# Fewer row transfers inside the attention, ties ordered on GpSimd, gate products behind the slot tiles, and result loads split by a barrier

## The chip, the cores and the metric

The kernel runs on one core of a Trainium2 chip. The metric is the device time of one execution in microseconds (us); the figure of a kernel is the median of its runs.

## What is computed

Two layers of a gated cross-attention decoder on x of shape (32, 64, 128), that is 2048 tokens of 128 channels, in float32:

```python
x = x + tanh(g_xattn[0]) * attention(layernorm(x), ctx, ctx, mask, Wq..Wo)   # 16 heads of 8
x = x + tanh(g_ffn[0])   * moe(layernorm(x), ...)                            # below
x = x + tanh(g_xattn[1]) * mlstm(layernorm(x), ctx, ctx, ...)                # 4 heads of 32
x = x + tanh(g_ffn[1])   * bitlinear_conv_ffn(layernorm(x), ...)             # 128 -> 512 -> 128

def moe(xf):                                  # 8 experts, 2 chosen for each token
    shared = gelu(xf @ Wfc_s + bfc_s) @ Wproj_s + bproj_s
    probs = softmax(xf @ Wr)
    topk_p, topk_i = top_k(probs, 2);  topk_p /= sum(topk_p)
    routed = sum over experts e of (gelu(xf @ Wfc[e] + bfc[e]) @ Wproj[e] + bproj[e]) * gate[:, e]
    return shared + routed
```

## The kernel before, in words

Each engine has its own list of instructions, written out by hand; engines meet only at semaphores, so the order of the work on an engine is the order in the code. Tokens lie in 16 tiles of 128 (T = 16), or 8 steps of two tiles (U = 8). There are three stages, each a block of the code, with a barrier of all engines between them (`clear_semaphores`, L89): every engine first drains, then GpSimd clears the stage's semaphores, then all go on.

**Attention (L281).** A loop of steps: TensorE makes scores and products, ScalarE the exponentials, VectorE maxima, subtractions and the residual (`norm1`, L822). GpSimd normalises each step's two tiles for the experts (`rstd1`, `apply1`, L428 and L436, into x2n); TensorE turns them (`transpose_x2`, L611) and multiplies with the router matrix (`router`, L620); VectorE copies the logits (`logits`, L868). The turning of step u waits until the logits of step u-1 are copied. For chunks of tiles (CHUNKS: tiles 0 to 5, 6 to 11, 12 to 15) VectorE ranks the experts (`compare_experts`, `rank_experts`, L115 and L126; ties go to the earlier expert), counts, and computes for each token and each of its two experts a row in a slot table in DRAM (`placed`, L901). GpSimd then writes the tokens there with indirect transfers, one for each tile and choice, 32 in all (`scatter_rows`, L170). SCATTERED says how many follow each of the last four steps of GpSimd's loop (L483): 3, 4, 4 and 2, so 13 in the attention; the other 11 of the first two chunks open GpSimd's list in the next stage, and the 8 of the last chunk follow them.

**Experts (L991).** TensorE runs the shared expert over four blocks of 512 tokens (`up`, `down`, L1127 and L1134; `down(2)` waits until VectorE has taken block 0 out of its bank, L1338). Beside it VectorE ranks the last chunk, builds the table of 39 slot tiles (NS), prepares weights of the later stage, and computes the gate values of the tokens (L1341 to L1348) and the sums of the later gates (L1350). These last need an exponential on ScalarE (L1114) and 16 small products on TensorE (`gate_mm`, L1167 to L1172), which stand ahead of the slot tiles on their engines. SP waits for all 32 scatters (L1058) and loads the 39 slot tiles in groups that end at CUTS. Then the slot tiles run as a pipeline: TensorE turns the rows (L1179), VectorE copies them and the weights of the tile's expert (`weights_of`, L1358, three tiles ahead), TensorE multiplies up (L1186), ScalarE applies gelu, TensorE multiplies down (L1196), VectorE adds the bias (`result`, L1368) and GpSimd scatters the result rows to tokens_y (L1100). When all have landed SP loads them back in eight transfers, two for each group of four tiles (L1064 to L1069), and the stage ends.

**Cell and feed-forward (L1429).** VectorE adds the results (`combine`, L2018, each for two tiles, waiting for its group's two loads) and normalises groups of four tiles (`normalised`, L2032); TensorE turns them, ScalarE copies them, GpSimd makes four masked copies of each group's 512 tokens (`queries`, L1534, groups 0 to 3), which the scores of the cell need. The chain then goes through `decays_scores`, `weighted_values`, GpSimd's powers and `deltas`, to the quantised feed-forward (`up`, L1876).

Of the kernel before, what the change touches and what calls it, by code (L numbers as in the profile page):

```python
# [34 lines left out]
SCATTERED = (0, 3, 7, 11, 13)  # L35
# [89 lines left out]

def rank_experts(dve, one, b, r):  # L126

    better, tie = rank_scratch(b, r)
    shape = [P, r.stop - r.start, E, E]
# [151 lines left out]
def attention(nc, b):  # L281
# [10 lines left out]
    with ExitStack() as ctx:  # L292
        def sb(name, shape, dt=F32):
# [7 lines left out]
         s.mv1, s.ve1, s.rs1, s.xn1, s.x2_mm, s.x2_copy, s.lg_mm, s.lg_copy, s.earlier, s.cleared_from, s.bias_mm, s.to_mm, s.to_steps, s.route, s.chosen, s.count_mm, s.counted, s.placed) = semaphores(nc, b, "att", """  # L301
# [3 lines left out]
            x2_mm x2_copy lg_mm lg_copy earlier cleared_from bias_mm to_mm to_steps route chosen count_mm counted placed""")  # L305
# [89 lines left out]
        def _(pool):  # L395
# [78 lines left out]
            add_bias(2)  # L474
            for u in range(U):
# [323 lines left out]
        def _(dve):  # L799
# [126 lines left out]
            for step in range(U + 3):  # L926
# [26 lines left out]
                if step == U:  # L953
                    dve.wait_ge(s.lg_copy, 6)
                    compare_experts(dve, route, b, slice(CHUNKS[1], CHUNKS[2]))
                    rank_experts(dve, route, b, slice(CHUNKS[1], CHUNKS[2]))
                if now:
                    subtract_max(step, 0)
                if step == 1:
# [26 lines left out]
def tokens_results(b):  # L986

    return b.xT2[:, :].rearrange("p (t d) -> p t d", d=D), b.x2n[:, :, 0:D]


def experts(nc, b):  # L991
# [9 lines left out]
    with ExitStack() as ctx:  # L1001
# [47 lines left out]
        def _(sp):  # L1049
# [15 lines left out]
            yd = b.tokens_y.rearrange("(t p k) d -> k p t d", p=P, k=2)  # L1065
# [38 lines left out]
        def _(act):  # L1104
# [8 lines left out]
            act.wait_ge(s.dif, 1)  # L1113
            act.activation(ex[:, :, :], dif[:, :, :], ACT.Exp).then_inc(s.ex, 1)  # L1114

            for j in range(NS):
# [6 lines left out]
                mm.then_inc(s.s_gelu, 1)  # L1123

        @block.tensor
        def _(pe):
# [40 lines left out]
            pe.wait_ge(s.prep, 1)  # L1167
            pe.wait_ge(s.tile_no, 2)
            for t in range(T):
                mm = pe.matmul(bank[5][:, 2 * H1 * t:2 * H1 * (t + 1)], b.ctxT[:, P * t:P * t + P],  # L1170
                               wkv[:, :, :].rearrange("p i h -> p (i h)"), start=True, stop=True)
            mm.then_inc(s.gate_mm, 1)  # L1172

# [36 lines left out]

        @block.vector
        def _(dve):
            one = in_turn(dve, s.route)
            compare_experts(dve, one, b, LAST)
            rank_experts(dve, one, b, LAST)
# [118 lines left out]
            for i in range(NBLK):  # L1334
                dve.wait_ge(s.dn_mm, i + 1)
                dve.wait_ge(s.upd, i + 1)
                flat = X[:, TB * i:TB * i + TB, :].rearrange("p t d -> p (t d)")
                dve.scalar_tensor_tensor(flat, bank[6 + i % 2][:, :], tg[:, 2:3], flat, ALU.mult, ALU.add).then_inc(s.upd, 1)  # L1338
            mean_values()

            dve.wait_ge(s.ex, 1)  # L1341
            one(dve.tensor_scalar(second[:, :, :], rank[:, :, :], 1.0, 1.0, ALU.is_equal, ALU.mult))
            one(dve.tensor_tensor(second[:, :, :], second[:, :, :], ex[:, :, :], ALU.mult))
            one(dve.tensor_reduce(ex2[:, :], second[:, :, :], AX_X, ALU.add))
            one(dve.tensor_scalar_add(gate[:, 0, :], ex2[:, :], 1.0))
            one(dve.reciprocal(gate[:, 0, :], gate[:, 0, :]))
            one(dve.tensor_scalar_mul(gate[:, 0, :], gate[:, 0, :], tg[:, 2:3]))
            dve.tensor_tensor(gate[:, 1, :], gate[:, 0, :], ex2[:, :], ALU.mult)  # L1348

            dve.wait_ge(s.gate_mm, 1)  # L1350
            dve.tensor_tensor(b.gates_ctx[:, :, :, :], bank[5][:, 0:T * 2 * H1].rearrange("p (t i h) -> p t i h", t=T, i=2),
                              b.gate_bias[:, :, :].unsqueeze(1).to_broadcast([P, T, 2, H1]), ALU.add)


# [3 lines left out]
            def weights_of(j, e):  # L1358
                ge(dve, s.s_dn, j - 2)
                ge(dve, s.y, j - 2)  # L1360
                dve.tensor_scalar_mul(w_now[:, j % 3, :], w_all[:, bass.ds(e, 1), :].rearrange("p a n -> p (a n)"), 1.0).then_inc(s.w_copy, 1)  # L1361

# [11 lines left out]
            dve.wait_ge(s.tile_no, 2)  # L1374
# [943 lines left out]
```

## Time and profile before

| | |
|---|---|
| median of 3 runs | 383.02 us (382.94 to 383.24) |
| the profiled execution | 380.4 us; its span, first to last instruction, 378.7 us |
| TensorE (PE) | 309.3 us busy, 82% |
| VectorE (DVE) | 265.4 us busy, 70% |
| ScalarE (ACT) | 187.8 us busy, 50% |
| GpSimd (POOL) | 197.4 us busy, 52% |
| mean granted TensorE clock | 0.919 of full speed |

The busiest engine has 18% of idle time, and the shares are means over three stages, so they say little about a change that moves work between stages. All instants here are us from the start of the span. In the rows, PE is a matmul, PEld a weight load, a POOL row is what GpSimd did, and SPq is the queue of transfers that SP issues. A row of a timeline has the start, the time it took, the engine, the line, and in brackets how long the engine had been idle and what ended that. A DRAIN is the instruction with which an engine waits for its own work ahead of a barrier.

### The profile page before, as it was taken

The numbers are of one execution on the slowest core, as the hardware profiler recorded it, in microseconds if no ns is written. First come the engines' busy times: TensorE is split into PE (matmuls) and PEld (weight loads), VectorE is DVE, ScalarE is ACT, GpSimd is POOL, SyncE is SP. The second block draws the span as 40 slices with busy tenths as digits, with TensorE's granted clock in tenths as the row PEclk, the third lists the DMA queues.
The fourth block names the chain that finished last, engine by engine and source line by source line (L and its number), as shares of the span: only waits on it lengthen the run. The fifth ranks groups of instructions, "written<-read, shape, count | busy, mean of one in ns | idle before, by whom it ended". The sixth has DMA issues, their size and how long they took to land. (4 is left out here: it accounts for less than half of the span.)

```text
span 378.7 us, 8796 instructions
## 1 busy us (share of the span) xinstructions
PE 309.3 (82%) x2906; PEld 225.4 (60%) x2906; DVE 265.4 (70%) x821; ACT 187.8 (50%) x479; POOL 197.4 (52%) x239
## 2 busy tenths in 40 slices
PE   1769999788639969799999999136498999999985
PEld 1547787566326668798888999135266344454342
DVE  4457988989525945588888885077648996866843
ACT  1468888686124420454554655031166466573332
POOL 4596576148857781044454555218989834322400
PEclk9989999999968987699999999855589999999999
DMA  4999200001101312233101000340000000000102
GB/s 118 215 333 269 76 2 3 2 10 38 38 14 56 108 42 61 59 90 86 54 26 35 28 29 31 90 134 0 1 2 0 3 1 2 1 29 2 29 0 57
DMA packets 35319, 20.57 MB, mean 54 GB/s; under 512 B 9490, under 2 KB 32954, under 8 KB 35274
## 3 DMA queue, kind: packets, MB, share of 16 engines
q1 hardware_dynamic: 32570, 15.57, 16.5%
q0 software_dynamic: 2272, 4.24, 3.5%
q8 instruction: 24, 0.39, 0.4%
q10 hardware_dynamic: 432, 0.20, 0.2%
q14 instruction: 21, 0.17, 0.1%
HBM read 14.12 MB, written 6.33 MB: 54 GB/s over the span
## 5 line engine op out<-in xcount | busy, mean ns | idle before, releaser
L1100 POOL DMA_INDIRECT tokens_y<-xs,to_i x39 | 40.2, 1031 | 56.4 <-DVE xs L1372 53.0
L1121 ACT ACTIVATE hs<-bank,w_now 128x128 f32<-128x128 f32 x156 | 44.6, 368 | 39.2 <-PE bank L1186 37.2
L1186 PE MATMUL bank<-xsT,w_now 128*128 128x128 f32 x312 | 45.6, 291 | 6.3 <-DVE xsT L1366 6.1
L1186 PEld LDWEIGHTS bank<-xsT,w_now 128*128 128x128 f32 x312 | 39.5, 198 | 11.1 <-DVE xsT L1366 10.6
L1886 PE MATMUL bank<-f_w1T,f_xs 128*64 128x512 f32 x192 | 44.7, 600 | 0.4 <-ACT f_xs L1668 0.3
L1196 PE MATMUL bank<-w_now,hs 128*128 128x128 f32 x312 | 41.4, 276 | 0.3 <-ACT hs L1121 0.3
L174 POOL DMA_INDIRECT slots_x<-x2n,slot_i x32 | 32.5, 1015 | 14.3 <-issue 8.7
L1196 PEld LDWEIGHTS bank<-w_now,hs 128*128 128x128 f32 x312 | 38.2, 193 | 0.5 <-ACT hs L1121 0.5
L1361 DVE TENSOR_SCALAR w_now<-w_all 128x1156 f32 x39 | 29.7, 763 | 8.4 <-DVE xs L1372 7.7
L1537 POOL TENSOR_SCALAR w_all<-w_all,dim_head 128x512 f32<-128x512 f32 x16 | 25.8, 1627 | 3.2 <-ACT w_all L1629 3.2
L1681 ACT ACTIVATE f_hs<-bank 128x512 f32<-128x512 f32 x16 | 9.6, 598 | 34.1 <-PE bank L1888 31.2
L836 DVE TENSOR_REDUCE smx<-bank 128x8 f32<-128x512 f32 x32 | 21.2, 684 | 6.7 <-PE bank L695 6.5
L1886 PEld LDWEIGHTS bank<-f_w1T,f_xs 128*64 128x64 f32 x192 | 12.9, 136 | 20.1 <-issue 18.8
L529 ACT ACTIVATE pt<-bank 128x512 f32<-128x512 f32 x32 | 18.9, 596 | 10.7 <-PE bank L710 10.5
L710 PE MATMUL bank<-ident,pr 128*128 128x128 f32 x128 | 20.0, 281 | 3.5 <-ACT ctxT L500 2.9
L524 ACT ACTIVATE pr<-pr 128x512 f32<-128x512 f32 x32 | 20.0, 626 | 4.3 <-DVE pr L841 4.3
L841 DVE TENSOR_TENSOR pr<-bank,smx 128x512 f32<-128x512 f32 x32 | 21.3, 683 | 0.5 <-DVE x2n L167 0.2
L1139 PE MATMUL bank<-w_all,h 128*128 128x128 f32 x128 | 16.6, 294 | 3.3 <-DVE X L1338 3.3
L1139 PEld LDWEIGHTS bank<-w_all,h 128*128 128x128 f32 x128 | 16.2, 209 | 4.6 <-issue 4.6
L710 PEld LDWEIGHTS bank<-ident,pr 128*128 128x128 f32 x128 | 14.2, 144 | 5.5 <-issue 3.2
L1131 PE MATMUL bank<-xT,w_all 128*128 128x512 f32 x26 | 14.4, 710 | 3.7 <-PEq L93 3.7
L1544 POOL TENSOR_TENSOR m_scaled<-m_hv,row 128x256 f32<-128x256 f32 x8 | 6.1, 758 | 21.0 <-ACT m_hv L1656 21.0
(304 smaller groups left out, 708.8 us busy)
## 6 DMA issues: line engine op xcount, KB each, us to landing
xs<-slots_x SPq DMA_DIRECT2D x39, 65.0 KB, 1.9
w_all<-in_L_ffn_Wfc SPq DMA_DIRECT2D x8, 256.0 KB, 5.8
w_all<-in_L_ffn_Wproj SPq DMA_DIRECT2D x8, 256.0 KB, 5.5
X<-in_x SPq DMA_DIRECT2D x4, 256.0 KB, 4.4
ctx_tok<-in_ctx SPq DMA_DIRECT2D x4, 256.0 KB, 5.0
xT<-tokens_y SPq DMA_DIRECT2D x4, 256.0 KB, 4.6
x2n<-tokens_y SPq DMA_DIRECT2D x4, 256.0 KB, 5.3
out_x<-X SPq DMA_DIRECT2D x3, 256.0 KB, 2.3
```

Of the source, the lines that this page charges most:

```text
L174: pool.indirect_dma_start(b.slots_x, bass.IndirectOffsetOnAxis(ap=b.slot_i[:, t, k:k + 1], axis=0), b.x2n[:, t, :], None).then_inc(b.scatt ...
L710: mm = pe.transpose(bank[2 + r % 2][:, P * bi:P * bi + P], pr[:, u % 2, r, bi, :], ident[:, :])
L836: dve.tensor_reduce(smx[:, r, :], bank[4 + r][:, :].rearrange("p (i k) -> p i k", k=S), AX_X, ALU.max).then_inc(s.smax, 1)
L841: dve.tensor_tensor(pr[:, u % 2, r, :, :].rearrange("p b (a k) -> p (b a) k", k=S), bank[4 + r][:, :].rearrange("p (i k) -> p i k", k=S), ...
L1100: pool.indirect_dma_start(b.tokens_y, bass.IndirectOffsetOnAxis(ap=to_i[:, j:j + 1], axis=0), xs[:, j, 0:D], None, bounds_check=2 * TOK - ...
L1121: mm = act.activation(hs[:, j % 2, c, :], bank[2 + j % 2][:, P * c:P * c + P], ACT.Gelu_apprx_tanh, bias=w_now[:, j % 3, W_B + c:W_B + c + 1])
L1139: mm = pe.matmul(bank[6 + i % 2][:, D * t:D * t + D], h[:, i % 2, c, P * t:P * t + P], w_all[:, E, W_DN + D * c:W_DN + D * c + D], start=c ...
L1186: mm = pe.matmul(bank[2 + j % 2][:, P * c:P * c + P], w_now[:, j % 3, W_UP + P * c:W_UP + P * c + P], xsT[:, j % 3, :], start=True, stop=True)
L1196: mm = pe.matmul(bank[6 + j % 2][:, 0:D], hs[:, j % 2, c, :], w_now[:, j % 3, W_DN + D * c:W_DN + D * c + D], start=c == 0, stop=c == NC - 1)
L1361: dve.tensor_scalar_mul(w_now[:, j % 3, :], w_all[:, bass.ds(e, 1), :].rearrange("p a n -> p (a n)"), 1.0).then_inc(s.w_copy, 1)
L1537: pool.tensor_scalar_mul(qm[:, h, r], xT[:, r], b.dim_head[:, h:h + 1]).then_inc(s.qm, 1)
L1886: pe.matmul(bank[4 + t % 2][S * b2:S * b2 + S, :], xs[:, 2 * t + b2, tap:tap + S], w1T[:, tap, :], start=tap == 0, stop=False)
```

## The change

1. **Transfers in the attention.** SCATTERED becomes (0, 4, 8): four scatters after step 4 and four after step 5 of GpSimd's loop, none after steps 6 and 7. The other 16 of the first two chunks open GpSimd's list in the experts.
2. **Ties on GpSimd.** The two elementwise operations of `rank_experts` that order ties become `order_ties`. For the first chunk they run on GpSimd, in its loop at u = 3, ahead of `add_bias(7)`; VectorE's comparison moves forward within step 5, and VectorE waits for GpSimd before the ranking sum. The other chunks keep them on VectorE.
3. **Gate values and gate products behind the slot tiles**, on ScalarE, TensorE and VectorE. VectorE copies the first three tiles' weights ahead of the shared expert's results, and `mean_values` stands ahead of the last of these.
4. **Result loads.** Group 0 is loaded at the end of the experts, groups 1 to 3 (six of eight loads) at the start of the next stage.
5. **Cell.** The masked copies of groups 0 and 1 move from GpSimd to ScalarE (`early_queries`), right behind the copies that they read; `normalised(0)` stands ahead of `combine(3)`.

```diff
-SCATTERED = (0, 3, 7, 11, 13)
+SCATTERED = (0, 4, 8)
...
-def rank_experts(dve, one, b, r):
+def order_ties(eng, one, b, r):
     better, tie = rank_scratch(b, r)
     shape = [P, r.stop - r.start, E, E]
-    one(dve.tensor_tensor(tie, tie, b.earlier[:, :, :].unsqueeze(1).to_broadcast(shape), ALU.mult))
-    one(dve.tensor_tensor(better, better, tie, ALU.add))
+    one(eng.tensor_tensor(tie, tie, b.earlier[:, :, :].unsqueeze(1).to_broadcast(shape), ALU.mult))
+    one(eng.tensor_tensor(better, better, tie, ALU.add))
+
+def rank_experts(dve, one, b, r):
+    better, tie = rank_scratch(b, r)
     one(dve.tensor_reduce(b.rank[:, r, :], better, AX_X, ALU.add))
...
# attention, GpSimd, loop over u
-                if 4 <= u:
-                    pool.wait_ge(s.placed, 1 if u < 7 else 2)
+                if u == 3:
+                    pool.wait_ge(s.compared, 1)
+                    order_ties(pool, rank_turn, b, slice(CHUNKS[0], CHUNKS[1]))
+                if 4 <= u < 6:
+                    pool.wait_ge(s.placed, 1)
                     scatter_rows(pool, b, SCATTERED[u - 4], SCATTERED[u - 3])
...
# attention, VectorE, loop over step
                 if now:
                     subtract_max(step, 0)
+                if step == 5:
+                    dve.wait_ge(s.lg_copy, 3)
+                    compare_experts(dve, route, b, slice(CHUNKS[0], CHUNKS[1]))
+                    dve.nop().then_inc(s.compared, 1)
...
                 if step == 5:
-                    dve.wait_ge(s.lg_copy, 3)
-                    compare_experts(dve, route, b, slice(CHUNKS[0], CHUNKS[1]))
+                    dve.wait_ge(s.ties, 2)
                     rank_experts(dve, route, b, slice(CHUNKS[0], CHUNKS[1]))
                     chosen(0)
...
+def load_results(sp, b, g):
+    yd = b.tokens_y.rearrange("(t p k) d -> k p t d", p=P, k=2)
+    r = slice(4 * g, 4 * g + 4)
+    for k, to in enumerate(tokens_results(b)):
+        sp.dma_start(to[:, r, :], yd[k][:, r, :]).then_inc(b.back_in[g], 16)
...
# experts, SP
-            for g in range(4):
-                r = slice(4 * g, 4 * g + 4)
-                for k, to in enumerate(tokens_results(b)):
-                    sp.dma_start(to[:, r, :], yd[k][:, r, :]).then_inc(b.back_in[g], 16)
+            load_results(sp, b, 0)
# experts, GpSimd
-            scatter_rows(pool, b, SCATTERED[4], 2 * CHUNKS[2])
+            scatter_rows(pool, b, SCATTERED[2], 2 * CHUNKS[2])
# experts, ScalarE: moved from ahead of the slot tiles to behind them
+            act.wait_ge(s.dif, 1)
+            act.activation(ex[:, :, :], dif[:, :, :], ACT.Exp).then_inc(s.ex, 1)
# experts, TensorE: moved in the same way
+            pe.wait_ge(s.prep, 1)
+            pe.wait_ge(s.tile_no, 2)
+            for t in range(T):
+                mm = pe.matmul(bank[5][:, 2 * H1 * t:2 * H1 * (t + 1)], b.ctxT[:, P * t:P * t + P],
+                               wkv[:, :, :].rearrange("p i h -> p (i h)"), start=True, stop=True)
+            mm.then_inc(s.gate_mm, 1)
# experts, VectorE: the gate values (L1341 to L1352) moved in the same way, and this order ahead of the slot tiles:
             for j in range(3):
                 weights_of(j, expert_of(j))
             e = expert_of(3)
+            for i in range(NBLK):
+                if i == NBLK - 1:
+                    mean_values()
+                dve.wait_ge(s.dn_mm, i + 1)
+                dve.wait_ge(s.upd, i + 1)
+                flat = X[:, TB * i:TB * i + TB, :].rearrange("p t d -> p (t d)")
+                dve.scalar_tensor_tensor(flat, bank[6 + i % 2][:, :], tg[:, 2:3], flat, ALU.mult, ALU.add).then_inc(s.upd, 1)
...
# cell, SP, ahead of its other work
+            for g in range(1, 4):
+                load_results(sp, b, g)
# cell, GpSimd: queries(0, 0) to queries(1, 3) removed
# cell, ScalarE, behind x_transposed(0) and x_transposed(1)
+            def early_queries(g):
+                r = slice(BLK * g, BLK * g + BLK)
+                act.wait_ge(s.xT_copy, g + 1)
+                for h in range(H1):
+                    act.activation(qm[:, h, r], xT[:, r], ACT.Copy, scale=b.dim_head[:, h:h + 1]).then_inc(s.qm_early, 1)
...
# cell, VectorE
             combine(2)
+            normalised(0)
             combine(3)
-            normalised(0)
```

## Rows read from the trace of the kernel before

**Rows 1.** Windows view: stretch, PE PEld DVE ACT POOL busy (count), granted clock, DMA share, GB/s.

```profile
150.00:160.00 10.00, 6.74 (x41) 6.34 (x41) 4.99 (x15) 3.72 (x10) 0.00 (x0) 0.61 0.26 62
```

**Rows 2.** Timeline of VectorE and GpSimd around step 5 of the attention.

```profile
70.75 0.56 DVE L130 TENSOR_TENSOR tie<-tie,earlier 128x384 f32<-128x384 f32 x1
...
66.79 0.74 POOL L426 TENSOR_TENSOR X<-X,bo_bc 128x256 f32<-128x256 f32 x1
75.37 0.23 POOL L432 TENSOR_SCALAR ve<-mv 128x2 f32<-128x2 f32 x1 [7.83 <-DVE mv L832]
```

**Rows 3.** Timeline of the attention's end, GpSimd, TensorE and VectorE.

```profile
83.11 1.23 POOL L174 DMA_INDIRECT slots_x<-x2n,slot_i  x1 [5.01 <-DVEq L904]
...
101.84 0.17 DVE L871 COPY lg<-bank 128x16 f32<-128x16 f32 x1 [0.99 <-PE bank L627]
...
104.14 1.59 POOL L440 TENSOR_SCALAR x2n<-X,mv,rs 128x128 f32<-128x128 f32 x2
105.78 0.44 PE L617 MATMUL bank<-ident,x2n 128*128 128x128 f32 x2 [3.98 <-POOL x2n L440]
...
107.80 0.18 DVE L871 COPY lg<-bank 128x16 f32<-128x16 f32 x1 [1.11 <-PE bank L627]
```

**Rows 4.** Line view of both stage ends, GpSimd: duration ns min/median/max, first and last start.

```profile
L292 POOLq DRAIN  x1: 6153/6153/6153, 104.1 to 104.1; - x1
L1001 POOLq DRAIN  x1: 5997/5997/5997, 239.4 to 239.4; - x1
```

**Rows 5.** Timeline of the experts' first part, GpSimd, VectorE and SP's queue.

```profile
112.11 1.06 POOL L174 DMA_INDIRECT slots_x<-x2n,slot_i  x1 [0.49 <-POOL ones L1074]
...
133.93 1.52 POOL L174 DMA_INDIRECT slots_x<-x2n,slot_i  x1 [0.30 <-issue]
134.10 1.23 DVE L1268 COPY pick<-row_tile 128x2048 f32<-128x2048 f32 x1
...
135.75 0.96 POOL L174 DMA_INDIRECT slots_x<-x2n,slot_i  x1 [0.30 <-issue]
...
139.10 43.58 SPq L1062 DMA_DIRECT2D xs<-slots_x  x39
```

**Rows 6.** Timeline to the first slot tiles, TensorE and VectorE.

```profile
136.26 9.01 PE L1139 MATMUL bank<-w_all,h 128*128 128x128 f32 x64 [3.29 <-DVE X L1338]
...
151.32 2.26 DVE L1361 TENSOR_SCALAR w_now<-w_all 128x1156 f32 x3 [0.76 <-issue]
...
153.84 2.08 PE L1186 MATMUL bank<-xsT,w_now 128*128 128x128 f32 x8 [3.26 <-DVE xsT L1366]
...
158.65 0.27 PE L1179 MATMUL bank<-ident,xs 128*128 128x128 f32 x1
```

**Rows 7.** The page's transfers (KB, us to landing), and the tile view of tokens_y.

```profile
xs<-slots_x SPq DMA_DIRECT2D x39, 65.0 KB, 1.9
...
DMA to landing us min/median/max: 2.9/5.1/5.8
```

**Rows 8.** Timeline of the experts' end, VectorE and SP's queue.

```profile
238.53 0.29 DVE L1372 TENSOR_TENSOR xs<-bank,w_now 128x128 f32<-128x128 f32 x1 [1.21 <-PE bank L1196]
...
241.80 0.39 SPq L1069 DMA_DIRECT2D xT<-tokens_y  x1
...
246.37 1.26 SPq L1069 DMA_DIRECT2D x2n<-tokens_y  x1
...
248.91 0.61 DVE L2021 SCALAR_TENSOR_TENSOR X<-xT,gate,X 128x128 f32<-128x128 f32 x2
```

**Rows 9.** Timeline of the cell's first part, all engines.

```profile
258.48 13.10 POOL L1537 TENSOR_SCALAR w_all<-w_all,dim_head 128x512 f32<-128x512 f32 x8 [1.47 <-ACT w_all L1629]
...
260.81 0.60 ACT L1629 ACTIVATE w_all<-bank 128x512 f32<-128x512 f32 x1 [2.44 <-PE bank L1806]
...
272.39 1.12 PE L1853 MATMUL bank<-w_all,ctxT 128*64 128x256 f32 x4
272.93 1.11 DVE L2037 TENSOR_SCALAR m_xn<-X,m_mv,m_rs 128x128 f32<-128x128 f32 x4 [1.86 <-POOL m_rs L1532]
```

More of the change, by code:

```diff
@@ L123, in compare_experts @@
     one(dve.tensor_tensor(tie, other, this, ALU.is_equal))
+def order_ties(eng, one, b, r):
+    better, tie = rank_scratch(b, r)
+    shape = [P, r.stop - r.start, E, E]
+    one(eng.tensor_tensor(tie, tie, b.earlier[:, :, :].unsqueeze(1).to_broadcast(shape), ALU.mult))
+    one(eng.tensor_tensor(better, better, tie, ALU.add))
 def rank_experts(dve, one, b, r):
     better, tie = rank_scratch(b, r)
-    shape = [P, r.stop - r.start, E, E]
-    one(dve.tensor_tensor(tie, tie, b.earlier[:, :, :].unsqueeze(1).to_broadcast(shape), ALU.mult))
-    one(dve.tensor_tensor(better, better, tie, ALU.add))
     one(dve.tensor_reduce(b.rank[:, r, :], better, AX_X, ALU.add))
@@ L300, in attention @@
          s.v_mm, s.v_copy, s.pt_mm, s.pt_copy, s.den_mm, s.den_ln, s.den_inv, s.pv_mm, s.at_done, s.wo_mm, s.res_x, s.st1,
-         s.mv1, s.ve1, s.rs1, s.xn1, s.x2_mm, s.x2_copy, s.lg_mm, s.lg_copy, s.earlier, s.cleared_from, s.bias_mm, s.to_mm, s.to_steps, s.route, s.chosen, s.count_mm, s.counted, s.placed) = semaphores(nc, b, "att", """
+         s.mv1, s.ve1, s.rs1, s.xn1, s.x2_mm, s.x2_copy, s.lg_mm, s.lg_copy, s.earlier, s.cleared_from, s.bias_mm, s.compared, s.ties, s.to_mm, s.to_steps, s.route, s.chosen, s.count_mm, s.counted, s.placed) = semaphores(nc, b, "att", """
             wqkv_in wo_in cols_in rows_in gates_in mask_in wr_in consts picks tg_done wT_mm wT_copy ctxT_mm
@@ L304, in attention @@
             smax ssub sexp v_mm v_copy pt_mm pt_copy den_mm den_ln den_inv pv_mm at_done wo_mm res_x st1 mv1 ve1 rs1 xn1
-            x2_mm x2_copy lg_mm lg_copy earlier cleared_from bias_mm to_mm to_steps route chosen count_mm counted placed""")
+            x2_mm x2_copy lg_mm lg_copy earlier cleared_from bias_mm compared ties to_mm to_steps route chosen count_mm counted placed""")
         x_in = semaphores(nc, b, "att", "x_in0 x_in1 x_in2 x_in3")
@@ L474, in _ @@
             add_bias(2)
+            rank_turn = in_turn(pool, s.ties)
             for u in range(U):
@@ L955, in _ @@
                     compare_experts(dve, route, b, slice(CHUNKS[1], CHUNKS[2]))
+                    order_ties(dve, route, b, slice(CHUNKS[1], CHUNKS[2]))
                     rank_experts(dve, route, b, slice(CHUNKS[1], CHUNKS[2]))
@@ L1164, in _ @@
             pe.matmul(bank[4][:, 0:2], b.ones[:, :], b.w_sum[:, :], start=True, stop=True).then_inc(s.total_mm, 1)
[L1167 to L1172, printed above, removed]
             def transpose_slots(j):
@@ L1214, in _ @@
             compare_experts(dve, one, b, LAST)
+            order_ties(dve, one, b, LAST)
             rank_experts(dve, one, b, LAST)
@@ L1333, in _ @@
             prepare_gates()
[L1334 to L1352, printed above, removed]
             def expert_of(j):
@@ L1361, in weights_of @@
                 dve.tensor_scalar_mul(w_now[:, j % 3, :], w_all[:, bass.ds(e, 1), :].rearrange("p a n -> p (a n)"), 1.0).then_inc(s.w_copy, 1)
+            dve.wait_ge(s.tile_no, 2)
+            dve.wait_ge(b.experts_in, 16 * (2 * E + 1))
+            dve.wait_ge(b.bias_done, 1)
+            for j in range(3):
+                weights_of(j, expert_of(j))
+            e = expert_of(3)
+            for i in range(NBLK):
[5 more added lines that the diff above has]
+                dve.scalar_tensor_tensor(flat, bank[6 + i % 2][:, :], tg[:, 2:3], flat, ALU.mult, ALU.add).then_inc(s.upd, 1)
             def slots_transposed(j):
@@ L1372, in result @@
                 dve.tensor_tensor(xs[:, j, 0:D], bank[6 + j % 2][:, 0:D], w_now[:, j % 3, W_BP:W_BP + D], ALU.add).then_inc(s.y, 1)
-            dve.wait_ge(s.tile_no, 2)
-            dve.wait_ge(b.experts_in, 16 * (2 * E + 1))
-            dve.wait_ge(b.bias_done, 1)
-            for j in range(3):
-                weights_of(j, expert_of(j))
-            e = expert_of(3)
             slots_transposed(0)
@@ L1426, in _ @@
                     e = expert_of(j + 4)
+            dve.wait_ge(s.ex, 1)
+            one(dve.tensor_scalar(second[:, :, :], rank[:, :, :], 1.0, 1.0, ALU.is_equal, ALU.mult))
+            one(dve.tensor_tensor(second[:, :, :], second[:, :, :], ex[:, :, :], ALU.mult))
+            one(dve.tensor_reduce(ex2[:, :], second[:, :, :], AX_X, ALU.add))
+            one(dve.tensor_scalar_add(gate[:, 0, :], ex2[:, :], 1.0))
+            one(dve.reciprocal(gate[:, 0, :], gate[:, 0, :]))
+            one(dve.tensor_scalar_mul(gate[:, 0, :], gate[:, 0, :], tg[:, 2:3]))
+            dve.tensor_tensor(gate[:, 1, :], gate[:, 0, :], ex2[:, :], ALU.mult)
+            dve.wait_ge(s.gate_mm, 1)
+            dve.tensor_tensor(b.gates_ctx[:, :, :, :], bank[5][:, 0:T * 2 * H1].rearrange("p (t i h) -> p t i h", t=T, i=2),
+                              b.gate_bias[:, :, :].unsqueeze(1).to_broadcast([P, T, 2, H1]), ALU.add)
 def cell_and_feed_forward(nc, b):
@@ L1440, in cell_and_feed_forward @@
     NOLARGER = 1.0e18
+    EARLY = 2
     with ExitStack() as ctx:
@@ L1693, in _ @@
             x_transposed(0)
+            early_queries(0)
             x_transposed(1)
+            early_queries(1)
             log_forget(0)
@@ L1838, in decays_scores @@
                 pe.wait_ge(s.rows_A, t // UG + 1)
-                pe.wait_ge(s.qm, H1 * (t // G) + H1)
+                if t // G < EARLY:
+                    pe.wait_ge(s.qm_early, H1 * (t // G) + H1)
+                else:
+                    pe.wait_ge(s.qm, H1 * (t // G - EARLY) + H1)
                 ge(pe, s.decay, t - 1)
```

15 lines of the change are left out of this document (2 added, 13 removed).

## The prediction, made before the changed kernel ran

> **What bounds the kernel now.** The chain that ended last reaches back only to the third stage's start, since a barrier ends each stage. So I read stage by stage: the timeline at each barrier for the engine that came last, then that engine's list backwards.
>
> *Attention's end.* GpSimd is last. Its normalisation of the last two tiles stands behind 11 scatters; TensorE waits 3.98 us for it and turns the rows at 105.78, the last logits are copied at 107.98 [rows 3]. Two scatters follow, and GpSimd's drain ends at 104.1 + 6.15 = 110.25 [rows 4]. The next stage's first scatter starts 1.86 later [rows 3 to 5].
>
> *Front of the experts.* The slot tiles could be loaded from 139.10, behind the last scatter [rows 5], so the first three are there by 139.1 + 2 x 1.12 + 1.9 = 143.2 (43.58 for 39 is 1.12 each) [rows 5, 7]. But the first up product runs at 153.84 [rows 6]: TensorE does the shared expert and the gate products first, and VectorE the shared results, the gate values and then the first weights. The first tiles run at the lower of the two clock levels, 1.2 GHz: 8 products in 2.08 us, granted clock 0.61 in 150 to 160 [rows 1, 6]. So the transfers are not the bound here, TensorE's and VectorE's lists are.
>
> *Experts' end.* The last result is made at 238.82. SP then waits for the last scatter and issues eight loads, 241.80 to 247.63; VectorE goes on at 248.91, 1.28 after SP [rows 8]. GpSimd's drain was over at 245.4 [rows 4].
>
> *Cell.* GpSimd's eight masked copies take 13.10, and the two small operations that VectorE's next normalisation needs stand behind them: VectorE idles 1.86 [rows 9]. From there the chain goes to GpSimd's next four copies and on to a part where TensorE is nearly always busy, so what is gained at these copies should reach the end.
>
> **The change part by part.**
>
> *1. Attention, -6.0.* VectorE loses two operations of 0.56 with their hand-over, 1.15 in step 5 [rows 2]. They go to GpSimd, where 256 columns cost 0.74, so 384 cost about 1.1 each, 2.2 together; GpSimd had 7.83 idle there, and VectorE has about 4 us of its step's work between comparison and ranking sum, so I cost them at nothing; if that cover failed, 1.15 would be lost again. Queued behind GpSimd's new wait is only a bias addition that is wanted four steps later. VectorE and TensorE alternate here, so I let the 1.15 reach the first scatter: 81.96 for 83.11 [rows 3]. From there to the last normalised tile GpSimd had 105.73 - 83.11 = 22.62 with 11 scatters among it; it now has 8. A scatter is 0.96 and a gap of 0.30, 1.26 [rows 5]. So 22.62 - 3 x 1.26 = 18.84, ending at 100.8. The turning of these tiles must wait for the logits of the step before, copied at 102.02 in the old run, and the path to them (GpSimd's tiles of step 6, then TensorE's list) is the same within 0.1: one scatter more after step 4, against the 1.15. Then 2.2 as before (105.78 to 107.98): 104.25. VectorE and TensorE now come last instead of GpSimd, and the barrier's gate moves from 110.25 to 104.25. Bounds: if GpSimd's drain takes its 6.15 whatever lies ahead of it, counted from 1.6 before the last normalisation's end as now (104.1 against 105.73), it ends at 100.8 - 1.6 + 6.15 = 105.35, 1.1 worse; nothing is gained below 104.25, since TensorE's list sets it. I take 104.25: both drains of the trace had transfers just ahead of them, and here five us of other work lie between.
>
> *2. Scatters in the experts, +0.35 +1.0.* They start 6.0 earlier and are 24 instead of 19: 5 x 1.26 = 6.3 more. So the last ends 0.35 later than before: the transfers that left the attention fill all that was gained. The three weight copies (2.26 [rows 6]) now run beside them. A scatter beside a 1.23 copy took 1.52 instead of 0.96, 0.56 more [rows 5]; at that ratio 2.26 of copies cost 1.03. Bounds 0 and 2.26. The trace shows these copies only behind the scatters, so I take the ratio.
>
> The Trainium skill (SBUF — State Buffer, section SBUF: two separate sides) says that VectorE and GpSimd share a port pair under an exclusive lock, and that a GpSimd transfer's descriptors wait for the end of a VectorE copy that holds it. The scatter of 1.52 agrees in kind; by the whole length of the copies this sum would be 1.2 us longer.
>
> *3. First slot tiles, -9.6.* The loads start 1.35 later, at 140.45. Tile 3 needs the second group, which ends with the 7th load: 140.45 + 6 x 1.12 + 1.9 = 149.1 [rows 5, 7]. Group 0 is there at 144.6; from the first up product, 0.8 later, to tile 3 it was 4.81 at the low clock [rows 6], about 4 at the high one: 149.4 at most. TensorE turns tile 3 at 149.1 instead of 158.65. The other branch: VectorE's preparation ended at 135.33 [rows 5], now 6.0 earlier, 129.3; weights 0.76 + 2.26, block 0's result 0.7: 133.0; TensorE's last two blocks 9.0 [rows 6]: 142.0. It is covered by 2.6. If these blocks ran at the low clock throughout, by up to 14.6, they would end at 147.6 and cost 3. The loop's pace, about 2 us a tile, is slower than the loads' 1.12, so the later groups are there in time. The removed exponential cost nothing here: its table change lay in ScalarE's idle time.
>
> *4. Experts' end, -2.2 +0.2.* Counted from the last result. SP issues two loads and is done at about 242.7. Behind the slot tiles stand now 16 gate products on TensorE (under 5 us, from the 238.5 at which it ended: 243.3), a table change and exponential on ScalarE beside the last tile, and nine small operations on VectorE, 2 us, beside TensorE's; so VectorE ends near 243.6. GpSimd's drain ended at 245.4 [rows 4], and I see no reason why it should be shorter: it is late next. The gate moves from 247.63 to 245.4. Bounds: with no drain 243.6, but VectorE's first operation needs group 0, issued until 242.7 and landing at least 2.9 later [rows 7], so no more than -3.4. The six loads start behind the barrier; group 1 is wanted after two `combine`s, about 3.4 after the stage's start, and the first pair of the old run landed in about that: 0.2 lost. Bound: with the 5.8 of the slowest [rows 7], about 3.
>
> *5. Cell, -1.2.* GpSimd's 13.10 leave the chain; ScalarE takes them in idle time: it copies 512 columns in 0.60 and stood idle 2.44 ahead of its second copy, which four of 0.60 fill, and it waits longer still behind it, while TensorE and VectorE make the gates' inputs [rows 9]. VectorE's 1.86 idle goes. Late next is TensorE: the scores ahead of the next turning end at 273.51, so from that alone only 0.6 is gained [rows 9]; some operations that ran beside GpSimd's copies get shorter and bring the scores forward. Between 0.6 and 1.86 I take 1.2. `normalised(0)` forward gives ScalarE its start 1.6 earlier, off the chain.
>
> Sum: -9.6 (parts 1 to 3 together) - 2.0 - 1.2 = -12.8. The profiled execution took 380.4, 1.7 of it outside the span, and the median is 2.6 above it; I take the 2.6 as unchanged: 367.6 profiled, **370.2** median.
>
> **The rivals.**
>
> *A. The front moves less.* GpSimd's drain ends the attention (+1.1), the ties come late (+1.15), or TensorE, idle longer ahead of its last two blocks, runs them at the low clock (+3). For: in the old run the clock is low after each long idle stretch. Against: TensorE has no new long wait but this one. All: 375.4.
>
> *B. The copies lock the scatters out for their whole length*, +1.2: 371.4. The one stretched scatter says half [rows 5]. It is the rule of the Trainium skill named in part 2.
>
> *C. Six late loads.* If groups 1 to 3 land like the slowest, VectorE waits 3 and what part 4 gave is gone: 373.2. Against: the old loads followed one another without a gap and kept ahead of VectorE.
>
> *D. Slower: the slot loop runs at the low clock.* Place: TensorE between 145 and 230. Price: two blocks of 8 products a tile, 2.08 instead of half that, so 2.1 a tile. It decides from 12.8 / 2.1 = 6 more tiles at 1.2 GHz than before; 12 tiles give 383.0 + 12.4 = 395. For: the loop now starts sooner after a wait. Against: in the old run it started after a longer one and the clock was high again from the third tile on, and the loop's TensorE is nearly always busy.
>
> *E. More than forecast*: no drain (-1.2), no lock (-1.0), TensorE at the high clock early in the cell (-1.5): 366.5 and under.
>
> **How the numbers follow.** Forecast with its bounds, 366.5 to 373: 0.56. A 0.15, B 0.10, C 0.09, E 0.05, D 0.05. The range takes in E's terms and all of A but its end: 365.8 to 375.5. 0.2% (0.8 us) is about what a measurement of this kernel tells from no change. A, B, C and E are all faster: 0.93; slower is D, 0.05; 0.02 between, where several prices meet.
>
> **What would show it.** Right: the last logits of the attention near 104.3, the first scatter of the experts near 106, 24 of them until 138, loads from 140.5, tile 3 turned near 149; the experts' gate set by GpSimd's drain; no GpSimd copies ahead of `normalised(2)`. Wrong: GpSimd's drain of the attention ending after the last logits; scatters over 1.4 apart; a granted clock of 0.5 beyond the third tile; VectorE waiting at `combine(2)`; idle time of TensorE ahead of the feed-forward as long as before.

## The result, and the profile after the change

The changed kernel takes **369.97 us** in the median of four runs (367.48 to 372.27), beside 382.98 for the kernel before: a ratio of 0.967, 95% interval 0.960 to 0.974. Forecast were 370.2 and 365.8 to 375.5. On another chip the same two gave 368.11 (six runs) and 381.52, ratio 0.965 (0.961 to 0.969); 0.966 to 0.972 had been expected of that repeat. That the median fits to 0.2 is partly chance: several terms of the sum are off, in both directions.

The profiled execution took 369.12 us, span 367.4. Its instants are read against the forecast in this table. "Repeat" is the profile of the changed kernel on the other chip (367.17, span 365.4).

| us from the start of the span | before | forecast | changed | repeat |
|---|---|---|---|---|
| first row transfer of the attention | 83.11 | 81.96 | 83.23 | 81.89 |
| first row transfer of the experts | 112.11 | 106.1 | 107.19 | 105.84 |
| last one starts | 135.75 | 137.1 | 138.18 | 136.77 |
| first slot load | 139.10 | 140.45 | 141.49 | 139.88 |
| slot tile 3 turned | 158.65 | 149.1 | 150.75 | 149.18 |
| first `combine` of the cell | 248.91 | 237.1 | 238.64 | 236.87 |
| first up product of the feed-forward | 293.40 | 280.6 | 281.92 | 280.12 |
| span | 378.7 | 365.9 | 367.4 | 365.4 |

The repeat follows the forecast within 0.6 all the way; the first profile is 1.0 to 1.7 later than the forecast from its first row on. That lag arises in the first 20 us, in work that the change doesn't touch. TensorE there in the timeline, first of the kernel before, then of the changed one (start, time, engine, line):

```profile
16.75 1.17 PE L695 MATMUL bank<-k,q 32*128 32x128 f32 x32
```

```profile
17.27 2.09 PE L704 MATMUL bank<-k,q 32*128 32x128 f32 x32
```

The same 32 score products take nearly twice as long, though the granted clock reads 1.00 for that stretch in both; in the repeat they take 1.2 again. So traces are compared below from the first row transfer of the attention on ("A").

The attention of the changed kernel, GpSimd, TensorE and VectorE; it answers to [rows 2, 3]:

```profile
68.73 1.01 POOL L130 TENSOR_TENSOR tie<-tie,earlier 128x384 f32<-128x384 f32 x1 [0.20 <-DVEq L972]
69.82 1.01 POOL L131 TENSOR_TENSOR better<-better,tie 128x384 f32<-128x384 f32 x1
...
73.04 0.69 DVE L850 TENSOR_TENSOR pr<-bank,smx 128x512 f32<-128x512 f32 x1 [0.21 <-DVE chosen L142]
75.49 0.23 POOL L437 TENSOR_SCALAR ve<-mv 128x2 f32<-128x2 f32 x1 [3.85 <-DVE mv L841]
...
100.21 1.64 POOL L445 TENSOR_SCALAR x2n<-X,mv,rs 128x128 f32<-128x128 f32 x2
...
105.08 0.17 DVE L880 COPY lg<-bank 128x16 f32<-128x16 f32 x1 [0.70 <-PE bank L636]
```

GpSimd orders the ties within its old wait (3.85 of it is left), and the last normalisation is done at 101.85, so the last logits no longer wait for it. The drains of both stage ends, by lines (duration in ns; first and last start), to be read against [rows 4]:

```profile
L297 POOLq DRAIN  x1: 2448/2448/2448, 100.2 to 100.2; - x1
L297 DVEq DRAIN  x1: 211/211/211, 105.1 to 105.1; - x1
```

```profile
L1022 POOLq DRAIN  x1: 6406/6406/6406, 231.1 to 231.1; - x1
L1022 DVEq DRAIN  x1: 306/306/306, 233.8 to 233.8; - x1
L1022 SPq DRAIN  x1: 122/122/122, 234.4 to 234.4; - x1
```

In the attention GpSimd's drain ends at 102.6 and VectorE sets the gate at 105.3. At the end of the experts it ends at 237.5, 3.0 behind the last of the others.

The front of the experts, all engines (against [rows 5, 6]), and the stretch behind it in windows (columns as in [rows 1]):

```profile
107.19 1.19 POOL L179 DMA_INDIRECT slots_x<-x2n,slot_i  x1 [0.51 <-POOL ones L1091]
...
128.38 2.33 DVE L1358 TENSOR_SCALAR w_now<-w_all 128x1156 f32 x3 [1.06 <-issue]
129.01 1.08 POOL L179 DMA_INDIRECT slots_x<-x2n,slot_i  x1 [0.31 <-issue]
130.39 1.15 POOL L179 DMA_INDIRECT slots_x<-x2n,slot_i  x1 [0.30 <-issue]
131.57 9.17 PE L1156 MATMUL bank<-w_all,h 128*128 128x128 f32 x64 [6.25 <-DVE X L1372]
138.18 0.96 POOL L179 DMA_INDIRECT slots_x<-x2n,slot_i  x1 [0.30 <-issue]
145.62 0.66 PE L1189 MATMUL bank<-ident,xs 128*128 128x128 f32 x2 [4.75 <-DMA xs<-slots_x]
146.45 2.08 PE L1196 MATMUL bank<-xsT,w_now 128*128 128x128 f32 x8 [0.17 <-DVE xsT L1377]
...
150.75 0.27 PE L1189 MATMUL bank<-ident,xs 128*128 128x128 f32 x1
```

```profile
142.00:152.00 10.00, 6.22 (x39) 5.70 (x40) 2.19 (x9) 2.33 (x9) 4.18 (x4) 0.83 0.26 60
152.00:162.00 10.00, 10.00 (x89) 9.63 (x88) 8.04 (x22) 5.81 (x21) 5.13 (x5) 1.00 0.33 86
```

TensorE now waits 4.75 for the slot loads; before, the loads waited for TensorE and VectorE. Behind the first tiles the loop runs at the full clock, as in the kernel before.

The experts' end and the cell (against [rows 8, 9]):

```profile
233.88 0.51 SPq L1009 DMA_DIRECT2D x2n<-tokens_y  x1
238.39 0.36 SPq L1009 DMA_DIRECT2D xT<-tokens_y  x1
...
238.64 0.61 DVE L2045 SCALAR_TENSOR_TENSOR X<-xT,gate,X 128x128 f32<-128x128 f32 x2
...
242.69 0.61 DVE L2045 SCALAR_TENSOR_TENSOR X<-xT,gate,X 128x128 f32<-128x128 f32 x2 [0.66 <-DMA x2n<-tokens_y]
...
260.33 1.11 DVE L2061 TENSOR_SCALAR m_xn<-X,m_mv,m_rs 128x128 f32<-128x128 f32 x4
```

VectorE's wait of 1.86 ahead of `normalised(2)` is gone; a wait of 0.66 for a late load has come at the third `combine`.

### The profile page after: what moved, and what is told of

It is laid out like the page before. It is cut to its first block and busy times, and to the rows that moved or that the text cites. A ratio compares the mean times of both kernels' runs of the same rounds, so it can differ in the third digit from the quotient of the medians.

```text
span 367.4 us, 8796 instructions
## 1 busy us (share of the span) xinstructions
PE 305.7 (83%) x2906; PEld 222.9 (61%) x2906; DVE 262.6 (71%) x819; ACT 191.1 (52%) x486; POOL 187.5 (51%) x233
## 5 line engine op out<-in xcount | busy, mean ns | idle before, releaser
L1377 DVE COPY xsT<-bank 128x128 f32<-128x128 f32 x39 | 11.3, 292 | 8.3 <-PE bank L1189 6.7
L1572 POOL TENSOR_TENSOR m_inv<-m_w,half_c 128x8 f32<-128x8 f32 x8 | 13.5, 1688 | 5.6 <-DVE m_w L2139 5.6
```

## The experiments

### Which part moved the front

The theory was that parts 1 and 3 are substitutes: the slot loop starts at the later of two branches, transfers with loads or TensorE with VectorE. Undone were the transfers, the order, and both; in a fourth run the ties went back to VectorE.

```diff
# e1_13_scatters
-SCATTERED = (0, 4, 8)
+SCATTERED = (0, 3, 7, 11, 13)
-                if 4 <= u < 6:
-                    pool.wait_ge(s.placed, 1)
+                if 4 <= u:
+                    pool.wait_ge(s.placed, 1 if u < 7 else 2)
...
-            scatter_rows(pool, b, SCATTERED[2], 2 * CHUNKS[2])
+            scatter_rows(pool, b, SCATTERED[4], 2 * CHUNKS[2])
# e2_old_order: ScalarE; TensorE's gate products and VectorE's list likewise
+            act.wait_ge(s.dif, 1)
+            act.activation(ex[:, :, :], dif[:, :, :], ACT.Exp).then_inc(s.ex, 1)
             for j in range(NS):
...
# e4_ties_dve
-                    dve.wait_ge(s.ties, 2)
+                    dve.wait_ge(s.lg_copy, 3)
+                    compare_experts(dve, route, b, slice(CHUNKS[0], CHUNKS[1]))
+                    order_ties(dve, route, b, slice(CHUNKS[0], CHUNKS[1]))
```

> The changed kernel with the old schedule of row transfers in the attention: 13 there (3, 4, 4, 2), 19 in the experts; all else as changed. Theory (parts 1 and 3 are substitutes: the slot loop starts at the later of two branches, the transfers with the slot loads, and TensorE's shared expert, and each part shortens one of them): the attention's gate goes back from 105.3 to about 110.4, set by GpSimd's drain, but with five transfers fewer behind it the last one starts near 136, 2 earlier than in the changed kernel, so the slot loads can start near 139. TensorE's last two shared blocks move from 131.6 to about 136.7 and end near 146, which is where the first slot tile is turned now (145.6). Tile 3 turned at about 151.2 instead of 150.75, and 370.4 in all, within 1 of the changed kernel. Rival (the sum as it was written, attention 6.0 on the path): 5 to 6 slower, near 375.5.

> The changed kernel with part 3 undone: exponential, gate products and gate values ahead of the slot tiles again, first weights behind them; the eight transfers stay. Theory (substitutes): VectorE's block result 0 comes 2.3 earlier (no weights ahead of it), TensorE's last two shared blocks run 129.3 to 138.4, and the first up product follows 8.6 behind them as in the kernel before: 147.0 instead of 146.45, tile 3 near 151.5. The slot loads (from about 141.2) are hidden. The gate values at the end of the experts cost nothing in the changed kernel, as GpSimd's drain ends 3 later than they do. 370.5 to 371.5 in all. Rival (gate work on the path by its own length, 3.6 of products and 4 of VectorE's list): 4 to 8 slower, 374 to 378.

> The changed kernel with the old 13 transfers in the attention and the old order ahead of the slot tiles, ties on GpSimd, result loads and cell as changed. Theory (substitutes): now both branches are long again: tile 3 turned near 158.7 as in the kernel before, 8 later than changed, so 378 in all, much more than the two single undoings add up to (1 to 2). Rival (the two parts add up): the sum of what the two single undoings cost.

> The changed kernel with the ties of the first chunk back on VectorE, at their old place behind the subtraction. Theory (step 5 of the attention alternates between VectorE and TensorE, and the two operations of 0.56 lie in it): the step from the third logits to the next subtraction takes 7.7 instead of 6.4, so first scatter, gate, last scatter, slot loads and end are all 1.15 to 1.3 later: 371.2. Rival (VectorE has slack in that step): 370.0, and the step keeps its 6.4.

| | ratio to before (95%) | first slot load, from A | tile 3 turned, from A |
|---|---|---|---|
| kernel before | 1 | 55.99 | 75.54 |
| changed (repeat) | 0.965 (0.961 to 0.969) | 57.99 | 67.29 |
| e1: 13 transfers | 0.973 (0.969 to 0.977) | 55.63 | 70.53 |
| e2: old order | 0.981 (0.977 to 0.985) | 57.43 | 72.68 |
| e3: both | 0.984 (0.981 to 0.987) | 55.96 | 74.23 |
| e4: ties on VectorE | 0.974 (0.971 to 0.978) | 59.92 | 68.70 |

The picture of two branches holds: e1's loads start 2.4 earlier than the repeat's, as they should with five transfers fewer, and tile 3 is nevertheless 3.2 later, since now TensorE's list comes last. The sizes expected of substitutes fell: the single undoings cost 3.2 and 5.4, both together 6.9, far from 0.5, 0.8 and 8; by the ratios they cost 3.2, 6.3 and 7.3 us. Two things were missing from that sum. In e1 (TensorE and VectorE):

```profile
110.97 7.16 PE L1148 MATMUL bank<-xT,w_all 128*128 128x512 f32 x10 [3.63 <-PEq L93]
...
118.34 0.19 DVE L1240 TENSOR_TENSOR slot<-bank,base 128x32 f32<-128x32 f32 x1 [3.72 <-PE bank L1168]
139.40 9.37 PE L1156 MATMUL bank<-w_all,h 128*128 128x128 f32 x64 [7.00 <-DVE X L1372]
148.75 0.42 PE L1189 MATMUL bank<-ident,xs 128*128 128x128 f32 x2
```

The ten shared products behind the barrier take 7.16, and 4.53 in both profiles of the changed kernel. VectorE waits for them, and its whole list comes 2.6 later: 136.7 was expected for TensorE's last two blocks, 139.40 was measured. In the three traces with 13 transfers (before, e1, e3) TensorE waits 3.4 to 3.7 ahead of these products and they take 6.5 to 7.3; behind the wait of 1.47 that the others have they take 4.53 in four traces and 6.2 to 7.3 in seven. So it isn't shown whether the longer wait or the single execution made e1's 2.6. With eight transfers and the new order the same delay is covered (tile 3 at 67.13 from A in e8 and e9); with 13 it isn't. In e2 (VectorE and TensorE, and GpSimd's memset):

```profile
141.76 1.95 DVE L1291 TENSOR_SCALAR v_sum<-v_sum 128x64 f32<-128x64 f32 x1
...
140.04 3.62 POOL L1108 MEMSET v<- 128x4224 f32 x1
...
146.59 2.26 DVE L1378 TENSOR_SCALAR w_now<-w_all 128x1156 f32 x3 [0.76 <-issue]
149.11 2.07 PE L1202 MATMUL bank<-xsT,w_now 128*128 128x128 f32 x8 [4.85 <-DVE xsT L1384]
```

Here everything on VectorE's list lies between the last shared block and the first tile: 10.4 instead of the 8.6 taken from the kernel before. 1.75 of it is one operation of 0.20 that takes 1.95 and ends when a GpSimd memset of 3.62 beside it does. Ahead of that the ten products took 7.22 here too, and TensorE's last two blocks start 47.8 from A instead of the 46.1 expected. So in both single undoings part of the cost may have another source than the part undone, and these runs don't say what the two would cost without it.

e4 shows the ties as expected in their own step, which lies ahead of A: from the third logits to the subtraction behind the ranking 66.28 to 73.98, 7.70, instead of 66.62 to 73.04, 6.42. Its ratio is 0.010 above the repeat's, more than 1.3 us would give. Its trace has more that isn't the edit's: 32 scores of 2.09 instead of 1.17 behind that step, and early shared products of 4.52 instead of 2.84 behind A.

### The experts' end

The theory was that GpSimd's drain sets this gate, so that up to six loads are free ahead of it.

```diff
-            load_results(sp, b, 0)
+            for g in range(4):          # e5; range(3) in e6
+                load_results(sp, b, g)
...
-            for g in range(1, 4):       # removed in e5; range(3, 4) in e6
```

> The changed kernel with all eight result loads ahead of the barrier, as in the kernel before. Theory (GpSimd's drain sets that gate, 6.2 behind the start of the last result scatter, SP's list only from seven loads on): SP begins 2.8 behind the last result and needs 5.8 for eight, so it ends about 1.8 behind the drain: the gate is 1.8 later than in the changed kernel; VectorE's combines then don't wait for a load (0.66 and about 0.75 in all in the changed kernel). Net 1.1 slower. Rival (the whole of part 4 is the loads): 2.2 slower.

> The changed kernel with groups 0 to 2 (six loads) ahead of the barrier and two behind it. Theory (drain sets the gate): six loads are issued within 3.7 of their start, 6.5 behind the last result, and the drain ends 6.9 behind it: the gate doesn't move, and the third combine doesn't wait any more: from the stage's first combine to the third 3.3 instead of 4.05; 0.7 faster in all. Rival (each load on SP's list counts): gate 1.9 later, 1 to 2 slower.

| | last result to first `combine` | first to third `combine` | ratio (95%) |
|---|---|---|---|
| kernel before | 10.09 | 3.30 | 1 |
| changed (repeat) | 8.07 | 4.06 | 0.965 (0.961 to 0.969) |
| e5: eight loads | 9.53 | 3.31 | 0.970 (0.966 to 0.974) |
| e6: six loads | 8.06 | 3.31 | 0.966 (0.961 to 0.971) |

Both came as the theory has it: six loads leave the gate where it is and take the wait away, eight make it 1.46 later. The 0.75 of e6 doesn't show in its time: its trace has the attention's early shared products at 4.54 instead of 2.84, and the spread between executions is larger than that. In e5's trace the feed-forward behind it, which is unchanged, took 87.0 instead of 85.3.

### What the drain costs

```diff
# e7_one_at_end
-SCATTERED = (0, 4, 8)
+SCATTERED = (0, 4, 8, 9)
...
+                if u == 7:
+                    scatter_rows(pool, b, SCATTERED[2], SCATTERED[3])
# e9_drains, GpSimd's loop over the slot tiles
             for j in range(NS):
+                if j in (0, 13, 26):
+                    pool.drain()
```

> The changed kernel with one more row transfer in the attention, behind GpSimd's last normalisation, and 23 in the experts. Theory (GpSimd's drain waits for a transfer issued shortly before it, about 6 from that transfer's start, and for nothing when the last one is 5 old): the scatter starts about 1.9 behind the start of the last normalisation, the drain ends 6 later, so the gate is 2.5 to 3 later than in the changed kernel, one scatter less takes back 1.3: slot loads 1.2 to 1.7 later, and as much in all. Rival (the drain is a fixed cost, or nothing): gate as in the changed kernel, loads 1.3 earlier, up to 1.3 faster.

My expectation for e7 fell. By lines and timeline of e7:

```profile
101.93 1.10 POOL L179 DMA_INDIRECT slots_x<-x2n,slot_i  x1 [0.17 <-issue]
...
L297 POOLq DRAIN  x1: 4696/4696/4696, 100.1 to 100.1; - x1
```

The drain ends at 104.8, 1.7 behind the end of a transfer that it directly follows, and VectorE's 105.2 still sets the gate. So the transfer was free there: loads at 56.24 from A instead of 57.99, tile 3 at 65.03 instead of 67.29. The time, 0.967 (0.962 to 0.972), doesn't tell it from the repeat; the trace loses about 1 again in the feed-forward, which is unchanged.

The drains of the runs together gave a rule: at the end of the experts 5.997 to 5.999 with 58 transfers in the stage (before, e1, e3), 6.326 with 62 (e7), 6.406 to 6.411 with 63 (the others without added drains), so 0.081 for each transfer. With few transfers a least time shows instead: the drain ends 1.7 to 2.0 behind the last one (e7; 13 transfers in the attention of before, e1 and e3). e9 tests the rule.

> The changed kernel with three more drains in GpSimd's list of the experts: ahead of the result transfers of slot tiles 0, 13 and 26. Theory (in the traces so far a drain ends the later of two instants: about 1.9 behind the last transfer's end, or 0.15 + 0.081 for each transfer since the drain before, which gives 4.85 for 58 and 5.25 for 63): the first takes 2.1 in a wait of 5.8, the others 1.9 each with time to catch up, and the last has 13 transfers instead of 63 and ends 1.9 behind the last transfer instead of 5.2. SP's two loads then set the gate, 2.9 earlier; VectorE's first combine waits for them to land and starts about 1.2 earlier, the third combine waits no more: 1.2 to 2.0 faster in all. Rival (the drain at the end of the experts is a fixed 6.4): the gate stays, each further drain costs GpSimd 5 to 6 and the last result transfers come late: 0 to 5 slower.

The three added drains, the one at the experts' end, and VectorE behind it, in e9:

```profile
L1115 POOLq DRAIN  x3: 2015/3120/3147, 146.4 to 205.7; - x3
L1022 POOLq DRAIN  x1: 2871/2871/2871, 230.8 to 230.8; - x1
...
237.07 0.61 DVE L2047 SCALAR_TENSOR_TENSOR X<-xT,gate,X 128x128 f32<-128x128 f32 x2 [1.79 <-DMA x2n<-tokens_y]
```

The first added drain has 24 transfers to pay for, the last of them over 7 us old, and takes 2.02, where 24 times 0.081 is 1.94. With 13 transfers since the drain before, the one at the end ends 1.7 behind the last transfer instead of 5.2. The first `combine` comes 6.84 behind the last result instead of 8.07, now waiting for its loads, and the third 10.14 instead of 12.12. So a drain of GpSimd pays for every indirect transfer since the drain before, and in these runs it ended no sooner than 1.7 behind the last of them. By time (0.968, 0.964 to 0.972) the gain isn't told from the repeat, again because other stretches ran slower; the ten products behind the barrier took 7.22 in this trace.

### The cell

```diff
# e8_queries_back, GpSimd, then ScalarE
             rstd(1)
+            queries(0, 0)
...
+            queries(1, 3)
             rstd(2)
...
-            early_queries(0)
...
-            early_queries(1)
# e10_order_back
             combine(2)
-            normalised(0)
             combine(3)
+            normalised(0)
```

> The changed kernel with the masked copies of groups 0 and 1 back on GpSimd (ScalarE's early ones removed); the order of normalised(0) stays as changed. Theory (the whole of VectorE's old wait of 1.86 behind GpSimd's copies was on the path): from the third combine to the first up product of the feed-forward 41.2 as in the kernel before, instead of 39.2: 2.0 slower, 0.5% of the time. Rival (the value the prediction took, TensorE's scores late next): 1.2 slower, 40.4. Other rival (its lower bound): 0.6, 39.8.

> The changed kernel with normalised(0) behind combine(3) again; ScalarE keeps the early masked copies. Theory (the earlier normalisation is on the chain): from the third combine to the first up product of the feed-forward 39.2 in the changed kernel, 41.2 in the kernel before, 40.6 with GpSimd's copies back; the 0.6 that is left belongs to this order, so 39.8 here. Rival (off the chain, as the prediction has it): 39.2.

From the third `combine` to the first up product it is 41.19 in the kernel before, 39.23 and 39.19 in the changed one, **40.60** in e8 and **39.86** in e10; where nothing of the cell is altered, e5, e6 and e9 give 39.25 to 39.61. So the copies are worth 1.0 to 1.4 and the order 0.25 to 0.67. The part behind the next turning, in which nothing was altered, scatters by 0.5 between the runs (19.1 to 19.6). Up to that turning it is 21.89 in the kernel before, 19.9 in the changed one, 21.52 in e8 and 20.33 in e10, so there the copies are worth 1.6 and the order 0.4. TensorE's rows of this turning, in the kernel before, the changed one, e8 and e10:

```profile
274.10 1.12 PE L1806 MATMUL bank<-ident,m_xn 128*128 128x128 f32 x4 [0.58 <-DVE m_xn L2037]
...
262.62 1.12 PE L1827 MATMUL bank<-ident,m_xn 128*128 128x128 f32 x4
...
263.86 1.12 PE L1833 MATMUL bank<-ident,m_xn 128*128 128x128 f32 x4
...
263.02 1.12 PE L1827 MATMUL bank<-ident,m_xn 128*128 128x128 f32 x4
```

By time e8 is at 0.973 (0.970 to 0.975) and e10 at 0.971 (0.965 to 0.978), more above the repeat than these stretches give; the unchanged feed-forward took 86.8 and 86.9 in their traces, 85.3 in the repeat's. For the order the mechanism shows. ScalarE in e10, then in the changed kernel (both have the third `combine` at 242.69):

```profile
248.92 2.56 ACT L1648 ACTIVATE w_all<-w_all,dim_head 128x512 f32<-128x512 f32 x4
251.38 0.57 ACT L1642 ACTIVATE w_all<-bank 128x512 f32<-128x512 f32 x1
```

```profile
247.28 2.56 ACT L1648 ACTIVATE w_all<-w_all,dim_head 128x512 f32<-128x512 f32 x4
250.96 0.60 ACT L1642 ACTIVATE w_all<-bank 128x512 f32<-128x512 f32 x1 [1.12 <-PE bank L1827]
```

With the old order the second copy stands behind the four early masked copies without a gap, 0.42 later, and TensorE's products for the gates wait for it. With the copies on GpSimd the order is worth about as much (21.89 to 21.52, kernel before against e8), so it isn't only a repair of what the move to ScalarE delays.

### A version from these results

One transfer more at the attention's end, the three drains, and smaller first groups of slot loads:

```diff
-    CUTS = (0, 3, 7, 13, 21, 30, 39)
+    CUTS = (0, 2, 4, 8, 15, 25, 39)
```

> A version with three edits: one more row transfer at the attention's end (23 in the experts), smaller first groups of slot loads (ends at 2, 4, 8, 15, 25, 39 instead of 3, 7, 13, 21, 30, 39), and the three drains. Theory, from the first transfer of the attention on: slot loads 1.75 earlier as in the run with one transfer at the end; first up product 1.1 earlier than that, since two loads are waited for instead of three; experts' end 1.2 to 2.0. About 4 faster than the changed kernel, 0.956 of the kernel before. Rival (TensorE's clock decides: with a shorter wait ahead of the first tile or a longer one it takes another level): up to 3 of it lost.

**364.26 us** (363.90 to 365.26), ratio 0.956 (0.953 to 0.958), against 0.965 (0.961 to 0.969) of the changed kernel: by the ratios 3.3 us faster than it, and 4.4% faster than the kernel before. Tile 3 is turned at 65.44 from A, no earlier than in e7: TensorE's shared blocks end at 144.2 and come last now (the ten products behind the barrier took 7.19), so the smaller groups gave nothing in this trace. What each of the three edits adds to the time wasn't measured singly.

## Why the prediction was right, and where it was not

**Attention, -6.0: held.** First transfer of the experts 112.11 to 105.84 in the repeat, 6.27; in the first profile 4.92, with the lag of its first 20 us in it. Rival A's drain didn't happen, and e7 says why: with nine transfers the drain needs only 1.7 behind a fresh one. The reason that I gave for the short drain (five us of other work ahead of it) was not needed.

**Transfers, +0.35 +1.0: held as a sum, with another make-up.** From the first to the last of 24 it is 30.99 and 30.93 (repeat), where the forecast has 31.0. But the three weight copies make only 0.31 of the 1.0: the two transfers beside them took 1.08 and 1.15 for 0.96. Most of the rest is transfers stretched earlier, beside other VectorE operations (1.26 and 1.37), which the step left as they were in the kernel before. That the two make up 1.0 is chance. In e6, e8, e9 and e10 the copies meet the transfers at other instants and cost 0.8 (1.56 and 1.15), so the ratio of one row does not carry over. Rival B's whole length, 2.26, came in no run. The transfers of 1.55 and 1.56 end 0.12 behind the end of a VectorE copy, and they lose only what reaches beyond their own 0.96; one of 1.60 in e8 ends 0.83 behind. In the 0.12 the traces agree with the rule of the Trainium skill (SBUF — State Buffer, section SBUF: two separate sides), by which a GpSimd transfer's descriptors wait for the end of the VectorE copy; the price that rival B drew from it was too high. The VectorE operation of 1.95 beside a memset in e2 is a wait of the kind that the rule describes, in the other direction.

**First slot tiles, -9.6: held.** 158.65 to 149.18 in the repeat, 9.47, and the loads are the late branch as the working has it. Its cover was called 2.6; TensorE waited 4.75. Its last two blocks took 9.17 behind a wait of 6.25, where 9.01 were counted, so rival A's low clock there did not come. How the gain divides was not in the prediction: of the 8.3 from A, undoing part 1 takes back 3.2, part 3 5.4, both 6.9 (e1 to e3).

**Experts' end, -2.2 +0.2: the second number failed.** The gate, set by GpSimd's drain, moved 2.02 against the last result. But the six late loads cost 0.75 at the third `combine`, not 0.2 (rival C's mechanism, at a quarter of its price). The drain, taken over unchanged from the kernel before, was not unchanged: it grew by 0.41 with the five transfers more in its stage.

**Cell, -1.2: too small.** 1.96 to 2.0 from the third `combine` on. The step that failed is "off the chain" for `normalised(0)`: about 0.4 of the gain is that order (0.25 to 0.67 by the first up product). The copies alone are worth 1.6 at the next turning and 1.0 to 1.4 by the first up product, where 1.2 was said.

**The sum.** On the profiled execution -12.8 was forecast; the repeat gives -13.3 in span, the first profile -11.3. The mis-sized terms of the cell and of the loads (-0.8 and +0.55) nearly cancel; the front and the gate fell short by 0.3, and the slot loop took 79.6 from tile 3 to its last result instead of 80.2, which wasn't followed up. The step from profile to median was off as well: 2.6 was carried over from the kernel before, and it is 0.85 and 0.94 here. So the profiled execution was 1.5 above its forecast, and the smaller step to the median made up for it. Rival D showed nothing of itself: in the windows from 152 to 222 the granted clock is 1.00.

## What to carry to other kernels

Work that leaves one of two branches ahead of a join gains only until the other branch comes last, so undo parts singly and together before crediting one of them, and look at which wait ends last at the join. When a copy moves to an idle engine, look at what is queued behind it there: the next work of that engine, here a copy that the gates need, may now come late. Where single executions scatter by more than an edit is worth, compare stretches of the traces between instants that the edit brackets.

## What the runs showed of the hardware that was not expected

GpSimd's drain costs 0.081 for each indirect transfer since its last drain, or ends 1.7 to 2.0 behind the last of them, whichever is later: 5.2 behind the last of 63. Drains in idle time on the way take that down to 1.7.

TensorE's level behind the barrier differs between executions of the same instructions. The windows of the same stretch, changed kernel and e9:

```profile
106.50:111.00 4.50, 4.48 (x15) 2.02 (x16) 3.41 (x10) 4.45 (x7) 3.29 (x4) 1.00 0.09 30
```

```profile
106.50:111.00 4.50, 4.50 (x6) 1.92 (x7) 3.37 (x10) 4.38 (x6) 3.23 (x4) 0.50 0.09 30
```

TensorE is busy throughout in both, at the granted clock 1.00 (2.4 GHz) in the one and 0.50 (1.2 GHz) in the other, after the same wait of 1.47. The feed-forward behind the first up product, the same in all kernels, took 85.2 to 85.5 in eight traces and 86.3 to 87.0 in six. Such stretches, at 16, 100, 106 and in the feed-forward, are of the size of the spread between the changed kernel's runs. What decides between the two was not tried.
